# The output projection of a fused attention and feed-forward block, in whole fp32 operands instead of high and low parts

**Profile.** One profiled execution on the slowest core, in us unless ns is written; L12 is line 12 of the kernel. 1 busy time (PEld: TensorE's weight loads), 2 busy tenths in 40 slices (PEclk: granted clock), 3 DMA queues, 4 the chain that ended last, 5 costly groups with the idle time before them and its releaser, 6 DMA issues. The chain is left out here.

```text
span 2038.2 us, 50187 instructions
## 1 busy us (share of the span) xinstructions
PE 1930.9 (95%) x18360; PEld 1682.5 (83%) x18360; DVE 1817.0 (89%) x3118; ACT 1240.5 (61%) x2772; POOL 1273.5 (62%) x1740
## 2 busy tenths in 40 slices
PE   1579999999999999999999999999999999999996
PEld 1457888888888888888888888888888888888875
DVE  6248999999999999999999999999999999999986
ACT  1356666666666666666666666666666666666541
POOL 2236766766676667667666766676676667666541
PEclk9689999999999999999999999999999999999997
DMA  2566556655655565566556545655564565456300
GB/s 86 111 132 124 112 111 121 123 115 111 127 119 111 118 126 118 111 121 123 113 113 123 123 110 117 127 115 113 121 123 115 112 126 121 108 118 117 64 22 21
DMA packets 206468, 226.31 MB, mean 111 GB/s; under 512 B 27280, under 2 KB 193680, under 8 KB 193936
## 3 DMA queue, kind: packets, MB, share of 16 engines
q1 hardware_dynamic: 199696, 221.53, 52.3%
q10 hardware_dynamic: 6528, 1.57, 0.4%
HBM read 154.34 MB, written 67.11 MB: 109 GB/s over the span
## 5 line engine op out<-in xcount | busy, mean ns | idle before, releaser
L874 PE MATMUL ring<-wguT,xqT 128*128 128x512 f32 (+1 forms) x2304 | 553.1, 384 | 2.3 <-DVE xqT L694 2.3
L874 PEld LDWEIGHTS ring<-wguT,xqT 128*128 128x128 f32 x2304 | 410.4, 189 | 65.5 <-DVE xqT L694 3.1
L874 PE MATMUL ring<-wdT,hqT 128*128 128x256 f32 (+1 forms) x2304 | 331.6, 293 | 6.8 <-DVE hqT L694 6.8
L584 ACT ACTIVATE pr<-st_bank 128x512 f32<-128x512 f32 x512 | 309.8, 605 | 36.2 <-PE st_bank L937 33.6
L750 DVE TENSOR_REDUCE mneg<-s_bank 128x8 f32<-128x1024 f32 x256 | 306.6, 1198 | 27.2 <-PE s_bank L967 27.0
L874 PEld LDWEIGHTS ring<-wdT,hqT 128*128 128x128 f32 (+1 forms) x2304 | 291.9, 190 | 25.4 <-DVE hqT L694 7.3
L462 POOL TENSOR_TENSOR h<-u,yh 128x192 f32<-128x192 f32 x128 | 85.7, 669 | 226.2 <-DVE u L734 226.0
L937 PE MATMUL st_bank<-qs,ks 99*128 99x128 bf16 x2048 | 202.3, 221 | 15.6 <-DMA qs<-mT 7.7
L458 POOL TENSOR_TENSOR h<-u,yh 128x512 f32<-128x512 f32 x128 | 193.4, 1511 | 27.2 <-DVE u L729 18.2
L937 PEld LDWEIGHTS st_bank<-qs,ks 99*128 99x128 bf16 x2048 | 142.3, 98 | 53.7 <-issue 23.4
L466 POOL TENSOR_SCALAR qx_s<-qx_amax 128x32 f32<-128x32 f32 x64 | 101.8, 1591 | 123.8 <-DVE qx_amax L671 123.8
(11 more groups left out here) (126 smaller groups left out, 4519.4 us busy)
## 6 DMA issues: line engine op xcount, KB each, us to landing
ks<-k_scr SPq DMA_DIRECT2D x384, 128.0 KB, 7.3
q_scr<-qparts SPq DMA_DIRECT2D x384, 64.0 KB
k_scr<-kparts SPq DMA_DIRECT2D x384, 64.0 KB
qs<-q_scr SPq DMA_DIRECT2D x64, 384.0 KB, 4.8
x_in<-in_x_dram SPq DMA_DIRECT2D x64, 256.0 KB, 2.9
c_in<-in_ctx_dram SPq DMA_DIRECT2D x64, 256.0 KB, 8.6
qs<-q_scr SPq DMA_DIRECT2D x64, 256.0 KB, 5.5
x<-in_x_dram SPq DMA_DIRECT2D x64, 256.0 KB, 2.7
```

Source lines behind the costliest of these rows:

```text
L584: nc.scalar.activation(pr[:, n % PR_BUFS], st_bank[:].rearrange("p (h t) -> p h t", h=4), ACT.Exp).then_inc(p_ready, 1)
L874: ins = pe.matmul(dst, lhs[a][k], rhs[b][k], start=(k == 0 and i == 0), stop=(k == n - 1 and i == 2))
```

**Starting point.**

| what | value |
|---|---|
| median time | 2038.68 us |
| profiled execution, its own time | 2040.05 us |
| its span | 2038.2 us |
| TensorE matmuls busy | 1930.9 us, 95% |
| TensorE weight loads busy | 1682.5 us, 83% |
| VectorE busy | 1817.0 us, 89% |
| GpSimd busy | 1273.5 us, 62% |
| ScalarE busy | 1240.5 us, 61% |
| mean granted TensorE clock | 0.981 |
| VectorE subtraction that writes the low part of aT | x64, median 677 ns |
| ScalarE copy that writes the high part of aT | x64, median 598 ns |

**Task.**

```python
Q = layernorm(x) @ W_q.T + b_q; K = ctx @ W_k.T + b_k; V = ctx @ W_v.T + b_v
attn = softmax(Q K.T / 4) V               # per head
x = x + tanh(g_xattn) * (attn @ W_o.T + b_o)    # the output projection is attn @ W_o.T
gate = fp4_linear(layernorm(x), w_gate); y = fp4_linear(layernorm(x), w_up)
x = x + tanh(g_ffn) * fp4_linear(silu(gate) * y, w_down)
```

**Change tried.**

`aT` becomes one fp32 tile, which ScalarE copies from PSUM. VectorE's subtraction for the low part is dropped. A new fp32 tile `woF` gets the whole transposed W_o in the setup, by one more VectorE copy; `woT` stays for the bias product of the setup. The output product multiplies `aT` by `woF`, one matmul for each half of the channels and each sequence.

```diff
+        woF = sb("woF", [P, KD, D])
...
-        aT = [sb(f"aT{i}", [P, KD, TOK], F32R) for i in range(2)]
+        aT = sb("aT", [P, KD, TOK])
...
-                (5, aT_lo, 1, 1),
+                (5, aT_ready, 1, 1),
...
-                    high(aT[0][:], AT, aT_ps, g + 1, proj_ps, g, aT_hi)
+                    high(aT[:], AT, aT_ps, g + 1, proj_ps, g, aT_ready)
...
                 dve.wait_ge(w_hi, n + 1)
+                if n == 3:
+                    dve.tensor_copy(woF[:], psum).then_inc(wo_full, 1)
...
-                if (g := group(it, 5)) is not None:
-                    low_part(aT, AT, aT_hi, aT_lo, g)
...
+                if n == 7:
+                    pe.wait_ge(wo_full, 1)
...
             def output_product(g, it):
-                pe.wait_ge(aT_lo, g + 1)
+                pe.wait_ge(aT_ready, g + 1)
                 wait_bank(pe, OP, it)
                 for b in range(BATCHES):
-                    ins = tokens_by_weights(OP, b, aT, woT)
+                    for k in range(KD):
+
+                        ins = pe.matmul(bank(OP)[:, b * D:(b + 1) * D], aT[:, k, b * SEQ:(b + 1) * SEQ], woF[:, k, :],
+                                        start=(k == 0), stop=(k == KD - 1))
                 ins.then_inc(proj_ps, 1)
```

More of the change, by code:

```diff
@@ L142, in flamingo_block @@
         w_lo = sem("w_lo")
+        wo_full = sem("wo_full")
         setup_fill = sem("setup_fill")
@@ L182, in flamingo_block @@
         aT_ps = sem("aT_ps")
-        aT_hi = sem("aT_hi")
-        aT_lo = sem("aT_lo")
+        aT_ready = sem("aT_ready")
         proj_ps = sem("proj_ps")
```

**Effect.** The kernel now needs 0.78% more time.

The changed kernel takes 2054.68 us (median of 4 runs, 2053.99 to 2056.44), the kernel before 2038.57 us in the runs beside it. The ratio is 1.0078 with a 95% interval of 1.0061 to 1.0096: 16 us slower. The forecast was 2064 us, in a range of 2044 to 2082.

What follows compares the result with a forecast made beforehand. The prediction took TensorE, busy 95% of the span, to bound the kernel. It added 29 us for the fp32 products and took off 4 us for shorter waits: 2038.7 + 29 - 4 = 2064 us, range 2044 to 2082.

Steps and rivals of the forecast that it cites:

- TensorE is the bound: Whole kernel: TensorE is busy 95% of the span, with no idle time before the matmul groups in steady state.
- the 29.3 that the prediction named: Steady loop on TensorE before the change: one pass over all stages takes about 29.3 us.
- Each fp32 product is two records that stream their columns twice: Output product: four fp32 products make eight records, each seeming to stream its columns twice, as read from the attention-value product.
- A record of 256 fp32 columns costs as much as 512 FP32r columns, 238 ns: Output product: eight records at 238 ns take 1.90 us against 1.45 now, 0.45 us more per group.
- The stand-in: FP32r records of 512 columns, 12 in 2.86 us or 238 ns each, priced the output product's 256-column fp32 records.
- The freed VectorE time returns 4 us: VectorE loses a 677 ns subtraction per group; shorter waits before the output product return 4 us over the run.
- The sum: Whole kernel: 2038.7 + 29 - 4 = 2064 us.
- the first term: Output product on TensorE: 0.45 us more per group, over 64 groups 29 us.
- The way to the other side: Output product: records stream columns once, eight cost 0.97 us, 0.48 less; with VectorE relief about 2007 us; faster given 0.12.

**Why the prediction was right in direction and too high in size.**

The changed kernel takes 2054.7 us against 2038.6 before. The main cause is TensorE's own time in the output product: TensorE sets the pace of the steady loop, and four whole-fp32 products, eight records of 216 ns or 1.73 us, replace 12 FP32r products of 120 ns, 1.44 us. With each set done a second time, the loop grew by exactly these amounts: from 29.79 to 31.52 us per group with whole fp32, and from 29.50 to 30.94 us with FP32r. The difference, 0.29 us, is the growth of the period that the change made (29.50 to 29.79 us); over 64 groups it bounds the cost at 19 us. From the first to the last output stage the trace shows 17.4 us.

- **TensorE is the bound, and fewer matmuls need not be less time.** Right: each added set of products lengthened the loop by all of its own time. A pass takes 29.50 us, not the 29.3 that the prediction named. The change removed two thirds of the matmul instructions of this stage and the kernel slowed down.
- **Each fp32 product is two records that stream their columns twice.** Right. The changed kernel shows eight records, and one of 256 columns takes 216 ns, where 512 column times at 2.4 GHz are 213.3 ns. The prediction read this from the attention-value product, whose records of 128 fp32 columns were as long as those of 256 FP32r columns. Lengths of records are weak evidence, since their ends are modelled; the distance of 216 ns is what bears the reading out. The Trainium skill, FP8 and Floating Point Precision, section TensorE Precision Notes, states that true fp32 makes four passes through the array; two records with two passes each agree with that.
- **A record of 256 fp32 columns costs as much as 512 FP32r columns, 238 ns.** This is the step that failed. It measured 216 ns, so the eight records cost 1.73 us and not 1.90. The stand-in was too dear for two reasons. The 238 ns are a mean over 12 records of 512 FP32r columns, whose first start stands right behind bf16 records: the first distance is 315 ns, the others are 228 to 240, about 231, and the first one alone puts 7 ns on the mean. The rest, 231 against 216 ns, goes with the FP32r records, which stood above their column time throughout: 231 ns for 512 columns and 120 ns for 256 in the output product, where the columns alone are 213.3 and 106.7 ns. With bf16 operands in the same 12 products their starts stood 109 ns apart and the period fell from 29.50 to 29.37 us, so 11 ns of each record went away with the FP32r operands. They aren't fixed: in the V projection, also in FP32r and of the same size and order, the starts stood 113 or 114 ns apart. A nearer relative stood in the trace of before: the plain fp32 transposes of 128 columns, four of which take 1007.76 - 1007.33 = 0.43 us, 108 ns each, or 216 for twice the columns.

  The Trainium skill, TensorE: Matmul & The Clock Gate, section Back-to-back issue gap, gives N / 2.4 + 2.5 ns as the warm gap of an isolated matmul. By it 512 column times take 215.8 ns, which the fp32 records match; for 256 columns it gives 109.2 ns, which the bf16 records match and the FP32r records, at 120 ns, don't. For a sustained stream of weight loads and matmuls the same section states about 131 ns at 512 columns; the records of this kernel, at 216 and 231 ns, don't come near it, and the measurement decides.
- **The freed VectorE time returns 4 us.** Not seen. The old products without VectorE's subtraction took 2038.74 us against 2038.04 (ratio 1.0003, 0.9989 to 1.0017) and kept the period at 29.50 us; the new products with the subtraction put back kept it at 29.79 us. A term of zero was the right one for the loop.
- **The sum.** Forecast +29 - 4 = +25 us, measured +16. The two misses had opposite signs, and that is luck: without the 4 us the forecast would have been 2068. With the measured record time the first term is 64 x 0.29 = 19 us at most. Only 56 of the 63 distances between groups are steady, which makes 16.4 us; the others belong to the fill and the drain of the pipeline, where TensorE has idle time. The remaining few microseconds lie there too, and they differ from one execution to the next; what sets them was argued from the granted clock, not shown.
- **The way to the other side, one pass per record (about 2007 us),** was ruled out by the record time of 216 ns.

**What to carry to other kernels.**

Price a whole-fp32 product at four column times (2 x 216 ns for 256 columns here) and three FP32r products at 3 x 120 ns (3 x 113 in the V projection): the split into high and low parts is the cheaper form for TensorE, at the cost of a subtraction elsewhere. If TensorE sets the pace and the other engine has slack, moving work from that engine to TensorE loses, however many instructions it saves. In a periodic pipeline, compare the distance between the same stage of two successive iterations: it resolved 0.01 us here, where medians of the whole run scattered by several microseconds.

**What the runs showed of the hardware that was not expected.**

- FP32r records of 256 columns start 120 ns apart in the output product and 113 in the V projection of the same trace, bf16 ones of the same shape 109, and whole-fp32 ones, which stream 512 column times, 216 ns. Of these only FP32r stands above its column time by more than 3 ns. Why, and why by 13 in one product and 7 in another of the same size and order, wasn't found.
- Behind a whole-fp32 product the first FP32r record's start is recorded 29 ns after that of the last fp32 record, though that one holds the array for 216 ns; the follower's group then looks 0.19 us longer (1.33 for 1.14 us). Read from the start of one stage to the start of the next, the fp32 product seemed to cost 1.54 us, 0.19 less than it does; the sum over both stages, or the period, doesn't have this flaw.
- Behind bf16 records the same 28 or 29 ns show. Where the last of the 12 bf16 products (109 ns apart) met the 384-column FP32r records, the next distance was 260 ns, and 28 + 260 is one distance of each kind (109 + 176) within 3 ns. Where bf16 records of 128 columns (56 ns apart) meet the 512-column FP32r ones, the next is 315 ns, and 28 + 315 = 343 is 56 ns more than 56 + 231. So some switches cost nothing and this one does; what sets that apart wasn't tried.
